# Attention scores as eight 64-row by 32-column tiles instead of two of 64 by 128

## What was changed

The two score matmuls of a step, each 64 rows by 128 columns of weights (keys) with 512 moving columns (queries), become eight of 64 rows by 32 columns with the same 512 moving columns. Matmul (q, hh) takes 32 keys of head hh and writes partitions 32q to 32q + 31 of the same bank as before; the heads alternate within each quarter. Waits, the semaphore after the last one, the data and the results stay as they are.

```diff
--- before.py
+++ after.py
@@ -1932,11 +1932,12 @@
             e.wait_ge(k.s["v_f"], 16 * j + 8)
         if n >= 2:
             e.wait_ge(k.s["a_e"], n - 1)
-        for hh in range(2):
-            r = hh * 64
-            mm = e.matmul(k.psA[:, (n % 2) * 1024 + hh * 512: (n % 2) * 1024 + (hh + 1) * 512],
-                          kp[r:r + 64, kc * 128:(kc + 1) * 128], qp[r:r + 64, b * 512:(b + 1) * 512],
-                          start=True, stop=True)
+        for q in range(4):
+            for hh in range(2):
+                r = hh * 64
+                mm = e.matmul(k.psA[q * 32:(q + 1) * 32, (n % 2) * 1024 + hh * 512: (n % 2) * 1024 + (hh + 1) * 512],
+                              kp[r:r + 64, kc * 128 + q * 32:kc * 128 + (q + 1) * 32],
+                              qp[r:r + 64, b * 512:(b + 1) * 512], start=True, stop=True)
         mm.then_inc(k.s["t_s"], 1)
 
     def product(j, i):
```

## The program it belongs to

```python
q = _split_heads(query @ q_w.T + q_b, h) / scale        # 16 heads of 64
k = _split_heads(query @ k_w.T + k_b, h)
v = _split_heads(query @ v_w.T + v_b, h)
scores = jnp.einsum('bhqd,bhkd->bhqk', q, k)
attn = jax.nn.softmax(scores.astype(jnp.float32), axis=-1).astype(query.dtype)
ctx = jnp.einsum('bhqk,bhkd->bhqd', attn, v)
...
# around it: x = x + _layernorm(_L1_attn_ref(_layernorm(x), ...))
```

## Where the time went without the edit

| | before |
|---|---|
| runs, median (lowest to highest) | 2349.59 us (2229.6 to 2358.43) |
| profiled execution | 2230.63 us, span 2228.8 us |
| TensorE busy | 2048.1 us, 92% of the span |
| ScalarE busy | 1346.2 us, 60% |
| VectorE busy | 1157.9 us, 52% |
| second attention's exponentials (line 2168) | 512, busy 526.6 us |
| second attention's scores (line 1937) | 1024, busy 200.3 us |

### One profiled run, no edit

One profiled execution on the slowest core, in us unless ns is written; L12 is line 12 of the kernel. 1 busy time (PEld: TensorE's weight loads), 2 busy tenths in 40 slices (PEclk: granted clock), 3 DMA queues, 4 the chain that ended last, 5 costly groups with the idle time before them and its releaser, 6 DMA issues.

```text
span 2228.8 us, 53593 instructions; the slowest of 8 cores (2217.5 to 2228.8 us)
## 1 busy us (share of the span) xinstructions
PE 2048.1 (92%) x19461; PEld 877.2 (39%) x19461; DVE 1157.9 (52%) x1988; ACT 1346.2 (60%) x1423; POOL 463.5 (21%) x825
## 2 busy tenths in 40 slices
PE   4999999987999999998999999999887889999995
PEld 2433333333444444444433333333333344444442
DVE  4667777677852283015355545554346676534213
ACT  2588888854763254004499999998954573036302
POOL 2123232355311130004000000000125541130002
PEclk9999999999999999999999999999998999999998
DMA  9221121341777722220143444433220558622236
GB/s 232 54 50 45 42 49 42 99 148 55 241 215 227 197 70 64 74 68 10 28 97 89 102 101 98 105 92 87 57 64 11 182 167 263 224 77 79 76 103 219
DMA packets 158949, 240.01 MB, mean 108 GB/s; under 512 B 34564, under 2 KB 87204, under 8 KB 158568
## 3 DMA queue, kind: packets, MB, share of 16 engines
q1 hardware_dynamic: 123192, 180.87, 28.2%
q0 software_dynamic: 35504, 55.72, 10.0%
HBM read 183.97 MB, written 41.94 MB: 101 GB/s over the span
## 4 chain that ended last, share of the span: by engine, by line
PE 68%; ACT 11%; issue 8%; DVE 6%; POOL 3%; DMA 2%; ACTq 0%; DVEq 0%; SPq 0%; POOLq 0%
PE psA L1282 11%; PE psA L1324 9%; PE psB L1324 9%; ACT pbuf L2168 6%; PE psB L1888 6%; PE psB L1282 5%; PE psA L1937 5%; PE psA L849 5%; PE psB L1950 3%; ACT pbuf L1075 3%; PE psB L886 3%; PE psA L338 2%; PE psB L1962 2%; PE psA L1871 1%; PE psB L1360 1%
## 5 line engine op out<-in xcount | busy, mean ns | idle before, releaser
L2168 ACT ACTIVATE pbuf<-psA,negb 128x1024 bf16<-128x1024 f32 x512 | 526.6, 1135 | 12.0 <-PE psA L1937 8.6
L1282 PE MATMUL psA<-xT,wb 128*128 128x512 bf16 x1408 | 316.2, 382 | 12.2 <-ACT hbuf L1580 6.3
L1075 ACT ACTIVATE pbuf<-psA,nb 128x1024 bf16<-128x1024 f32 (+1 forms) x320 | 295.4, 988 | 48.9 <-PE psA L849 47.9
L1324 PE MATMUL psA<-wb,hbuf 128*128 128x512 bf16 x896 | 232.3, 379 | 0.5 <-DVE s_ss L1536 0.5
L1324 PE MATMUL psB<-wb,hbuf 128*128 128x512 bf16 x896 | 231.9, 379 | 0.0
L1937 PE MATMUL psA<-qpair,kpair 64*128 64x512 bf16 x1024 | 200.3, 386 | 18.6 <-ACT pbuf L2168 13.1
L1282 PEld LDWEIGHTS psA<-xT,wb 128*128 128x128 bf16 x1408 | 137.3, 98 | 178.5 <-issue 19.8
L1950 PE MATMUL psB<-pbuf,v_km 128*32 128x512 bf16 x2048 | 195.8, 383 | 0.7 <-ACT pbuf L2168 0.6
L1000 DVE TENSOR_SCALAR pbuf<-pbuf 128x1024 bf16<-128x1024 bf16 (+1 forms) x320 | 136.5, 432 | 89.1 <-ACT pbuf L1075 88.4
L1282 PE MATMUL psB<-xT,wb 128*128 128x512 bf16 x640 | 146.3, 382 | 3.8 <-ACT hbuf L1580 3.8
L1166 POOL DMA_DIRECT2D wq_scr<-wb x128 | 76.7, 599 | 298.4 <-ACT wb L1416 153.4
(11 more groups left out here) (272 smaller groups left out, 3099.7 us busy)
## 6 DMA issues: line engine op xcount, KB each, us to landing
wb<-wq_scr SPq DMA_DIRECT2D x144, 256.0 KB, 2.7
wq_scr<-wb POOLq DMA_DIRECT2D x128, 256.0 KB, 5.2
wraw<-w1t SPq DMA_DIRECT2D x32, 512.0 KB, 6.3
wraw<-w2t SPq DMA_DIRECT2D x32, 512.0 KB, 6.4
al_wf<-wupt SPq DMA_DIRECT2D x64, 256.0 KB, 3.3
al_wf<-wdnt SPq DMA_DIRECT2D x64, 256.0 KB, 3.0
wraw<-wupt SPq DMA_DIRECT2D x32, 512.0 KB, 5.2
wraw<-wdnt SPq DMA_DIRECT2D x32, 512.0 KB, 5.5
```

The lines of the kernel that those rows point to most:

```text
L1075: e.activation(k.pbuf[it.e % NP0][:].rearrange("p (h c) -> p h c", c=512)[:, :, it.off:512], slot.rearrange("p (h c) -> p h c", c=512)[:, ...
L1282: mm = e.matmul(ff_pair(k, hc)[:, th * 512:(th + 1) * 512], f.wb[(p * 64 + 2 * hg + c // 4) % NW][:, (c % 4) * 256 + hx * 128:(c % 4) * 25 ...
L1324: return e.matmul(ff_bank(k, tt), f.hbuf[:, hc * 1024 + tt * 128:hc * 1024 + (tt + 1) * 128], w[:, (hc % 2) * 512:(hc % 2 + 1) * 512], sta ...
L2168: e.activation(k.pbuf1[n % NP1][:], k.psA[:, (n % 2) * 1024:(n % 2 + 1) * 1024], AF.Exp, scale=1.0, bias=k.negb[j % 2][:]).then_inc(k.s["a ...
```

## On the chip

Run time went up by 1.2%.

The kernel with eight score tiles took 2268.8 us (median of 6 runs, 2250.95 to 2298.65), the kernel before 2235.34 us in the same comparison (median of 6 runs; the 2349.59 us of the table and of the prediction is the median of the first three of them). In some runs the cores of a die have a lower granted clock and the time is some per cent longer, and the ratios of this document leave such runs out. By that ratio the kernel takes 1.0124 times the time of before, 95% interval 1.0085 to 1.0164: slower by 1.2%. The profiled execution took 2252.63 us against 2230.63 us.

A forecast was written before the change was run, and what follows sets the result against it. The prediction took ScalarE to bound the second attention, with TensorE close behind. About 13 us of 20.6 (8.6 idle on scores, most of 12.0 spread) off the 2349.59 us median gave 2337 us, range 2208 to 2362.

The forecast's parts named there:

- a gain of about 13 us: Second attention, ScalarE: part of 20.6 us, the 8.6 us idle on scores plus most of 12.0 us spread in exponentials.
- the 2% either way: Whole kernel: a time within 2% of before, chance 0.86; faster by over 2% had 0.03, slower 0.11.
- at most 24 us: Second attention: exponentials and idle time take 538.6 us, 512 steps at ScalarE's floor of 1.005 us take 514.6 us.
- the forecast's slow case: Scores: the heads take turns, 0.23 us more a step, about 60 us over 448 steps, 2410 us; slower by over 2%: 0.11.
- the 0.09 us that each crossing: TensorE, second attention: each change between 128-column and 32-column tiles costs 0.09 us, 0.18 us in a step of 0.87 us.
- The expected 92 us: TensorE, second attention: both crossings gone, 0.18 us in each of 512 steps, won on an engine that ScalarE holds back.
- nothing is added to the streaming: Scores: the eight tiles run together, and the six extra matmuls a step have other parts of the array; no added time.

## Looking back

### Why the prediction was wrong

The forecast was a gain of about 13 us; the kernel lost 22.0 us in the profiled execution, 1.2% by the ratio. That 2268.8 us lies between the forecast's bounds of 2208 and 2362 us, and the loss within the 2% either way that had most of the chance, is the width of these bounds and not the mechanism.

The main causes: with eight tiles of 64 rows by 32 columns the next group of matmuls starts 340 ns after the scores and not 319, which costs 8.6 of the 19.1 us that the second attention's first seven pairs of heads lost (471.3 to 490.4 us). And TensorE runs out of code while the weight loads hold the DMA engines, 6.0 us of pauses and up to 3.9 us of the lower clock after them.

What was right: TensorE and ScalarE stand close together in the second attention, with little to win (at most 24 us was reckoned) because ScalarE can't do a step in less than 1.005 us. The eight tiles do share the array: eight score matmuls take 0.41 us together, so the forecast's slow case, scores that stream twice, didn't come. What came, tiles that share the array and crossings that stay, had no sum in the forecast.

The step that failed first: the forecast laid the 0.09 us that each crossing between the scores and their neighbours costs to the tiles' columns, 128 against 32, and took both crossings as gone once the scores have 32 columns. They stayed: from scores to projections it is now 0.34 us (0.32 before), from product to scores 0.32 us as before. A tile has rows too, and the scores have 64 where all others have 128. With eight score tiles of 128 rows by 32 columns the way into the scores from the denominators fell from 0.33 to 0.23 us, from the product from 0.32 to 0.22 us where nothing was waited for, and two turns of scores took 0.43 us, nothing on top. With the projections made 128 columns wide, a crossing from 0.23 to 0.32 us came up between them and the product. So either difference alone costs about 0.1 us, and the change traded a crossing in columns and rows for one in rows. The Trainium skill, "TensorEngine Tiling (Array Packing)", Key Properties, lists it so: changing the tiling mode, not just the tile, drains TensorE. By that rule, 64 by 32 beside 128 by 32 is still a change of mode, and the traces agree, with 0.09 to 0.12 us for each. The expected 92 us of TensorE time a stage were therefore none.

The second: "nothing is added to the streaming" missed 21 ns. The distance from the first score matmul to the next group is 340 ns with eight tiles and 319 with two. With four tiles of 64 by 64 it is 340 as well, so it comes with 64-row tiles narrower than 128 columns, not with their number; why is open. The Trainium skill, "TensorE: Matmul & The Clock Gate", Measured speedup vs the span model, adds about 4 ns for each further tile that runs at the same time; the traces show about 3 ns from start to start (the last of four starts after 10 ns, the last of eight after 23 ns). That isn't the 21 ns, since four and eight tiles have the same distance. The forecast also had ScalarE bound the whole attention. In the 448 steps with projections that is so for few: of the scores of the kernel before that follow a product or the denominators, 63 of 388 (core 0) start with the end of an exponential, and the others follow on TensorE's own work. So the 21 ns reached the end almost in full: the time a step rose by 19 ns, 8.6 us of the 19.1 us. In the last pair, where TensorE has time over, 0.2 us was lost (63.5 and 63.7 us).

The third was not in the forecast at all: the six extra pairs of weight load and matmul a step were counted as array work, and they are also code. TensorE's code comes from memory in loads of 16 KB, 256 matmuls and weight loads each, 100 instead of 77 in this stage, through the same DMA engines as the 256 KB loads of the next pair's query and key weights. Where both meet, TensorE stops in the middle of a group of scores, 5.2 us in the profiled core, with no wait in the program there; two code loads there lay 11.8 us apart, where 5.4 is usual, and the clock fell from 2.4 to 1.2 GHz. All 27 such pauses of the 8 cores end 2.2 to 2.7 us after a load of code has started, and on each core they lie a multiple of 256 matmuls and weight loads apart, to within 2. Such pauses grew from 0.0 to 6.0 us (mean of the cores), the time at the low clock from 5.5 to 13.2 us, together up to 10 us of the 19.1. With the weight loads left out of both kernels the pauses and the low clock were gone (0.3 us, none), and the eight tiles cost 11.0 us instead of 22.0 in the profiled executions. With four tiles, which have the longer step but a third of the extra code, the pauses stayed at 0.2 us. With two tiles and each projection matmul cut in two, which makes 90 loads of code but puts the extra code in the steps with projections, there were none.

So the measured loss of 1.2% has two causes of about equal size: the score group is 21 ns longer in steps that TensorE bounds, and TensorE runs out of code while the weight loads hold the DMA engines. The gain didn't come because the crossings depend on the rows as well. Two things stay open: why narrow tiles of 64 rows are 21 ns longer, and by what number of instructions a step the pauses begin. 28 a step had none, 32 had 0.2 us, 40 had 6.0 us; but two score tiles with extra code at the very place of the weight loads weren't run, so that the rate there decides is argued from these comparisons and not shown by itself.

### What to carry to other kernels

Read a crossing between groups of matmuls by both sizes of the tile: only where rows and columns are the same on both sides does the next group follow without some 0.1 us. Count a split matmul as instructions too, and look at what DMA runs where the stream of instructions is densest: a pause marked "issue" inside a group that waits for nothing, with a bulk load under way, may be code that came late, and it is if a load on the instruction queue starts just before its end (2.2 to 2.7 us here). A win on an engine beside the bounding one is at most the other's slack, while a loss on it goes to the end almost in full.

### What was not expected of the hardware

- Eight matmuls on tiles of 64 by 32 start within 23 ns and by the profile's modelled ends are over together after 410 ns; four of 64 by 64 end after 410 ns too, two of 64 by 128 after 389 ns.
- A change of tile rows (64 to 128) and one of tile columns (128 to 32) each put about 0.1 us between groups of matmuls, and both at once no more than one: 0.319 us from scores to projection before, of which 0.215 us is one turn.
- A pause of 5.2 us for code and the 1.2 GHz after it: matmuls at 0.60 to 0.63 us, the granted clock 0.65 from 1314 to 1320 us and 1.00 again after 1320 us.
- TensorE takes in its code 256 matmuls and weight loads at a time, and the pauses for code sit at the same place of such a load each time, so that they wander through the work: mostly 3329 instructions from one to the next, where a pair of heads has some 3298.
